# Mixture stages' end: gathered rows added tile by tile between the shared units, slots freed by tile, four sum buffers, no loop on TensorE

## The diff under test

- The slots are freed by tile: `collect(g, t)` adds the four rows of one tile, one behind the other, and counts `used` once for each tile. GpSimd's tile t waits for `used` of tile t - 8, not of the whole group.
- VectorE's order is written anew: in the turn of group g it splits group g + 2, and puts the four tiles of group g - 1 between the two units of group g + 1 and `own_part(g)`. Only the last group's four tiles stand alone at the end.
- Four sum buffers in place of two. The two new ones lie in the part of `big` that held the steps' results, so SyncE waits for the last store of these results before it loads residuals 2 and 3, and loads them ahead of the normalised rows of groups 2 and 3.
- TensorE's loop is gone: for each g it issues `z_turn(g + 2)`, `z_up(g + 1)`, `z_down(g)`, written out. ScalarE's order follows.

```diff
-        xr = big[:, 12 * NT * E1:16 * NT * E1].rearrange("p (b t d) -> p b t d", b=2, d=D)
+        xr = [part.rearrange("p (t d) -> p t d", d=D) for at in (12, 14, 0, 2) for part in (big[:, at * NT * E1:(at + 2) * NT * E1],)]
...
             def residual(g):
-                if g >= 2:
-                    sp.wait_ge(out_stored[g % 2], 16 * (g // 2))
-                sp.dma_start(xr[:, g % 2], xv[:, g * GT:(g + 1) * GT]).then_inc(xs_in[g % 2], 16)
+                if g >= 4:
+                    sp.wait_ge(out_stored[g % 4], 16 * (g // 4))
+                sp.dma_start(xr[g % 4], xv[:, g * GT:(g + 1) * GT]).then_inc(xs_in[g % 4], 16)
...
+            for part in range(2):
+                sp.wait_ge(stored[part], 16 * (COLS // BODY))
+            for g in range(2, 4):
+                residual(g)
             for g in range(2, 4):
                 again(g)
...
-                    sp.wait_ge(used, g + 1)
+                    sp.wait_ge(used, g * GT + GT)
...
-                if g + 2 < NG:
-                    residual(g + 2)
+                if 1 <= g and g + 3 < NG:
+                    residual(g + 3)
...
-                if t >= TAKE and t % GT == 0:
-                    gp.wait_ge(used, (t - TAKE) // GT + 1)
+                if t >= TAKE:
+                    gp.wait_ge(used, t - TAKE + 1)
...
-            for b in range(2):
-                z_turn(b, b, 0)
+            z_turn(0)
+            z_turn(1)
             pe.wait_ge(*lo_done(E1 + SHARED - 1))
-            for b in range(2):
-                z_up(b, b)
-            with pe.Fori(0, NG // 2 - 1) as i:
-                for b in range(2):
-                    z_turn(i * 2 + (b + 2), b, i + 1)
-                    z_down(i * 2 + b, b)
-                for b in range(2):
-                    z_up(i * 2 + (b + 2), b)
-            for b in range(2):
-                z_down(NG - 2 + b, b)
+            z_up(0)
+            for g in range(NG):
+                if g + 2 < NG:
+                    z_turn(g + 2)
+                if g + 1 < NG:
+                    z_up(g + 1)
+                z_down(g)
...
+            def z_unit(g, n):
+                if g < NG:
+                    z_mult(g, n)
+                    z_low(g, n)
+
+            def z_split(g):
+                if g < NG:
+                    for k in range(KC):
+                        split(g, k, zx_hi, pa, zx_lo)
...
-            def collect(g):
-
+            def collect(g, t):
+
+                if not 0 <= g < here:
+                    return
+                n = g * GT + t
                 dve.wait_ge(po_free, g + 2)
+                dve.wait_ge(taken[n % TAKE], 16 * TOPK * (n // TAKE + 1))
                 for k in range(TOPK):
-                    for t in range(GT):
-                        n = g * GT + t
-                        if k == 0:
-                            dve.wait_ge(taken[n % TAKE], 16 * TOPK * (n // TAKE + 1))
-                        last = dve.scalar_tensor_tensor(xr[:, g % 2, t], takes[:, n % TAKE, k], coef[:, n, k:k + 1], xr[:, g % 2, t],
-                                                        ALU.mult, ALU.add)
+                    last = dve.scalar_tensor_tensor(xr[g % 4][:, t], takes[:, n % TAKE, k], coef[:, n, k:k + 1], xr[g % 4][:, t],
+                                                    ALU.mult, ALU.add)
                     if k < TOPK - 1:
                         st.link(last)
                 last.then_inc(used, 1)
...
             for g in range(NG):
-                z_mult(g, 0)
-                z_low(g, 0)
-                z_mult(g, 1)
-                if g % 2 and g + 1 < NG:
-                    for k in range(KC):
-                        split(g + 1, k, zx_hi, pa, zx_lo)
-                z_low(g, 1)
-                if g % 2:
-                    own_part(g - 1)
-                    if g + 1 < NG:
-                        for k in range(KC):
-                            split(g + 2, k, zx_hi, pa, zx_lo)
-                    own_part(g)
-                    for each_g in (g - 1, g):
-                        if each_g < here:
-                            collect(each_g)
+                z_split(g + 2)
+                collect(g - 1, 0)
+                z_unit(g + 1, 0)
+                collect(g - 1, 1)
+                z_unit(g + 1, 1)
+                collect(g - 1, 2)
+                own_part(g)
+                collect(g - 1, 3)
+            for t in range(GT):
+                collect(NG - 1, t)
```

More of the change, by code:

```diff
@@ L793, in moe @@
         stored = [sem("stored0"), sem("stored1")]
-        xs_in = [sem("xs_in0"), sem("xs_in1")]
+        xs_in = [sem(f"xs_in{b}") for b in range(4)]
         xn_in = [sem("xn_in0"), sem("xn_in1")]
@@ L798, in moe @@
         taken = [sem(f"taken{s}") for s in range(TAKE)]
-        used, out_stored = sem("used"), [sem("out_stored0"), sem("out_stored1")]
+        used, out_stored = sem("used"), [sem(f"out_stored{b}") for b in range(4)]
         xv = x_in.rearrange("(t p) d -> p t d", p=P)
@@ L918, in _ @@
                 if g < here:
-                    sp.wait_ge(used, g + 1)
+                    sp.wait_ge(used, g * GT + GT)
                 else:
                     sp.wait_ge(po_free, g + 2)
-                sp.dma_start(ov[:, g * GT:(g + 1) * GT], xr[:, g % 2]).then_inc(out_stored[g % 2], 16)
-                if g + 2 < NG:
-                    residual(g + 2)
-            for part in range(2):
-                sp.wait_ge(out_stored[part], 16 * (NG // 2))
+                sp.dma_start(ov[:, g * GT:(g + 1) * GT], xr[g % 4]).then_inc(out_stored[g % 4], 16)
+                if 1 <= g and g + 3 < NG:
+                    residual(g + 3)
+            for b in range(4):
+                sp.wait_ge(out_stored[b], 16 * (NG // 4))
             if here < NG:
@@ L1055, in z_up, with z_down @@
                     last.then_inc(zh_ready, 1)
-            def z_down(g, b):
+            def z_down(g):
                 pe.wait_ge(zh_lo, g * SHARED + SHARED)
@@ L1064, in z_down @@
                         cols = slice(t * P, (t + 1) * P)
-                        last = mm3(pe, out, z_hh[b][:, n, cols], z_hl[b][:, n, cols], zw_hi[:, c:c + D], zw_lo[:, c:c + D],
+                        last = mm3(pe, out, z_hh[g % 2][:, n, cols], z_hl[g % 2][:, n, cols], zw_hi[:, c:c + D], zw_lo[:, c:c + D],
                                    n == 0, n == SHARED - 1)
@@ L1227, in _ @@
             act.wait_ge(o_ready, TILE_STEPS)
-            for g in range(2):
-                z_turned(g)
+            z_turned(0)
+            z_turned(1)
             for g in range(NG):
-                z_silu(g, 0)
-                z_high(g, 0)
-                z_silu(g, 1)
-                if g % 2 and g + 1 < NG:
+                if g and g + 1 < NG:
                     z_turned(g + 1)
-                z_high(g, 1)
-                if g % 2 and g + 1 < NG:
-                    z_turned(g + 2)
+                for n in range(SHARED):
+                    z_silu(g, n)
+                    z_high(g, n)
         @block.vector
@@ L1490, in _ @@
             dve.wait_ge(factored, 1)
-            for g in range(2):
-                for k in range(KC):
-                    split(g, k, zx_hi, pa, zx_lo)
+            z_split(0)
+            z_split(1)
+            for n in range(SHARED):
+                z_unit(0, n)
             for g in range(NG):
-                z_mult(g, 0)
-                z_low(g, 0)
-                z_mult(g, 1)
-                if g % 2 and g + 1 < NG:
-                    for k in range(KC):
-                        split(g + 1, k, zx_hi, pa, zx_lo)
-                z_low(g, 1)
-                if g % 2:
-                    own_part(g - 1)
-                    if g + 1 < NG:
-                        for k in range(KC):
-                            split(g + 2, k, zx_hi, pa, zx_lo)
-                    own_part(g)
-                    for each_g in (g - 1, g):
-                        if each_g < here:
-                            collect(each_g)
+                z_split(g + 2)
[8 more added lines that the diff above has]
+                collect(NG - 1, t)
 H0, DK0 = 16, 16
```

22 lines of the change are left out of this document (11 added, 11 removed).

## The program it belongs to

```
x = x + 0.5 * _L1_ffn_ref(layernorm(x), gate_w, w1, w2, w3, ws1, ws2, ws3)   # stage d
x = x + _L1_attn_ref(layernorm(x), w_q, w_k, w_v, w_o)                       # stage e
x = x + 0.5 * _L1_ffn_ref(layernorm(x), gate_w, w1, w2, w3, ws1, ws2, ws3)   # stage f

def _L1_ffn_ref(x, ...):
    weights, indices = _gate(xt, gate_w)          # 4 of 16 experts for each token
    c = zeros(T, 16).at[arange(T)[:, None], indices].add(weights)
    h1 = einsum('td,edi->tei', xt, w1); h3 = einsum('td,edi->tei', xt, w3)
    a = silu(h1) * h3
    y = einsum('tei,eid,te->td', a, w2, c)        # the routed experts
    z = silu(xt @ ws1) * (xt @ ws3) @ ws2         # the shared expert, for every token
    return y + z
```

## Where the time went without the edit

| | us |
|---|---|
| median of three timed executions (4214.3 to 4228.52) | 4223.28 |
| the profiled execution, its own time | 4221.2 |
| its span, from the first to the last instruction | 4219.3 |
| end of stage d (from 2283 to 2384) | 101 |
| end of stage f (from 3968.3 to 4219.3) | 251 |
| 128 gathers of stage f: first start, last start | 3973.06, 4188.31 |

### Profiler output for the unedited kernel

How to read it: one execution, slowest core, us unless ns; L and a number is a source line. 1 busy time by engine, 2 the same in 40 slices (tenths; PEclk the granted TensorE clock), 3 DMA queues, 4 the chain that set the end, 5 groups by cost and what they waited for, 6 DMA issues and landing times. The chain is left out here.

```text
span 4219.3 us, 71315 instructions
## 1 busy us (share of the span) xinstructions
PE 3408.0 (81%) x23668; PEld 2582.5 (61%) x23669; DVE 2388.2 (57%) x4826; ACT 2007.5 (48%) x4064; POOL 1204.3 (29%) x1030
## 2 busy tenths in 40 slices
PE   4599948989897379982698699999999999369742
PEld 4499934555554369972597566656656665259732
DVE  4644446656664544437755576676576665775443
ACT  1566624444443266653444365565565555344310
POOL 2154321121211134532464022022112200246554
PEclk6699978999997589995799899999999999579976
DMA  3243220000002143424355301011001100435542
GB/s 124 92 108 89 34 63 6 17 17 26 17 16 96 42 131 81 89 32 140 104 167 151 130 26 31 3 30 31 24 9 31 32 6 1 145 106 169 159 126 86
DMA packets 209034, 293.92 MB, mean 70 GB/s; under 512 B 32992, under 2 KB 170208, under 8 KB 208480
## 3 DMA queue, kind: packets, MB, share of 16 engines
q1 hardware_dynamic: 155744, 176.32, 12.6%
q0 software_dynamic: 52992, 113.82, 11.5%
HBM read 193.20 MB, written 96.86 MB: 69 GB/s over the span
## 5 line engine op out<-in xcount | busy, mean ns | idle before, releaser
L2456 ACT ACTIVATE e_prob<-e_s_ps,e_small 128x512 f32<-128x512 f32 x512 | 346.9, 684 | 174.3 <-PE e_t_ps L2346 90.3
L2592 DVE TENSOR_REDUCE e_small<-e_s_ps 128x2 f32<-128x1024 f32 x256 | 313.1, 1224 | 137.7 <-PE e_s_ps L2333 130.3
L1864 ACT ACTIVATE b_pt<-b_t_ps 128x1024 f32<-128x1024 f32 (+3 forms) x256 | 180.8, 706 | 311.1 <-PE b_t_ps L1796 310.1
L2547 POOL TENSOR_TENSOR e_wide<-e_small,const 128x512 f32<-128x512 f32 x64 | 66.6, 1041 | 774.6 <-DVE e_small L2681 774.6
L2346 PE MATMUL e_t_ps<-const,e_prob 128*128 128x128 f32 x2048 | 270.0, 274 | 9.8 <-ACT e_pt L2445 6.1
L2367 PE MATMUL e_z_ps<-e_pt,e_v 128*64 128x512 f32 x1024 | 275.5, 617 | 0.4 <-DVE e_zf L2688 0.4
L2346 PEld LDWEIGHTS e_t_ps<-const,e_prob 128*128 128x128 f32 x2048 | 235.2, 141 | 56.5 <-issue 21.8
L2047 DVE TENSOR_REDUCE b_small<-b_s_ps 128x2 f32<-128x1024 f32 (+3 forms) x256 | 209.8, 820 | 84.9 <-PE b_s_ps L1775 80.8
L2598 DVE COPY e_pt<-e_t_ps 128x512 f32<-128x512 f32 x256 | 175.5, 685 | 70.4 <-PE e_t_ps L2346 64.6
L692 DVE TENSOR_TENSOR ae_h_lo<-ae_hid,ae_h_hi 128x512 fp32r<-128x512 f32 x128 | 88.7, 693 | 205.9 <-ACT ae_h_hi L639 183.8
L692 DVE TENSOR_TENSOR ce_h_lo<-ce_hid,ce_h_hi 128x512 fp32r<-128x512 f32 x128 | 88.6, 693 | 206.0 <-ACT ce_h_hi L639 182.8
(11 more groups left out here) (779 smaller groups left out, 11223.6 us busy)
## 6 DMA issues: line engine op xcount, KB each, us to landing
o_rows_dram<-d_big SPq DMA_DIRECT2D x36, 512.0 KB
o_rows_dram<-f_big SPq DMA_DIRECT2D x36, 512.0 KB
ae_raw<-w_dram SPq DMA_DIRECT2D x16, 1024.0 KB
ce_raw<-w_dram SPq DMA_DIRECT2D x16, 1024.0 KB
d_big<-x_dram SPq DMA_DIRECT2D x16, 512.0 KB, 8.9
f_big<-x_dram SPq DMA_DIRECT2D x16, 512.0 KB, 9.2
d_raw<-m_dram SPq DMA_DIRECT2D x54, 128.0 KB, 3.4
f_raw<-m_dram SPq DMA_DIRECT2D x54, 128.0 KB, 3.4
```

The costliest lines, as they stand in the source:

```text
L1864: act.activation(pt[:, kt % 2, a, :, 0:width], t_ps[:, :, 0:width], ACT.Exp).then_inc(p_ready, 1)
L2456: act.activation(prob[:, at], s_ps[:, at], ACT.Exp, bias=nmx[:, at:at + 1], accum_out=sums[:, buf, h * QT + s:h * QT + s + 1]).then_inc(p_ ...
L2592: dve.tensor_reduce(nmx[:, at:at + 2], s_ps[:, at:at + 2], AX.X, ALU.max, negate=True).then_inc(mx_ready, 1)
```

## On the chip

The changed kernel's median is 4174.4 us (four runs, 4171.9 to 4179.6) against 4224.1 for the kernel before, measured beside it. The forecast was 4188, in a range from 4138 to 4220: right in direction, inside the range, and too small a gain. From profiled execution to profiled execution (4221.2 to 4176.9) it is 44.3 us where 33 were forecast.

The account below looks back on a forecast made before the run. Stage f's end was taken as a chain of waits, with TensorE's counts late while GpSimd issues gathers. From 4221.2 us, -20.4 - 12.5 - 1 + 1 = -33 gave 4188 us, range 4138 to 4220.

Parts of the forecast that it names:

- The late counts: Stage f: while GpSimd issues gathers, TensorE's counts reach other engines late, all about 4.5 us after the gathers stop.
- Term 1: GpSimd's pauses in stage f: four in place of three, 33.3 us in place of 53.7, -20.4 (bounds -28 and -4).
- Term 2: Stage f's tail behind the last gather: 17.5 us in place of 30.0, -12.5 (bounds -17 and -1.6).
- Term 3: Stage d's end: tiles between units gain up to 4.7 us, later rows cost some 2.5; -1 (bounds -4 and +3).
- Term 4: TensorE's written-out code, some 450 instructions a stage brought in once: +1 us (bounds 0 and 2).
- rival D: Stage f: each freed tile's gathers hold counts back again, 24 tiles each with a pause; +127, 4348 us; chance 0.12.
- At nothing: Priced at zero: four sum buffers, since in stage f the residual's wait ends long before the late count of `z_down`.
- B: Stage f: the counts are no longer late and GpSimd never pauses; 4143 us; chance 0.13.
- C: Stage f: VectorE frees only three or four tiles before a late count, eight pauses eat the gain; 4220 us; chance 0.13.
- The rule on ports: VectorE's two-input collects contend with GpSimd's SBUF reads: at worst 67 us on GpSimd's chain, no gain left; trace disagreed.

Follow-up runs that it names:

- paced kernel: The changed kernel with a GpSimd subtraction of 128 x 256 ahead of each of stage f's 128 gathers; 4228.0 us (one run).

## Afterwards

### Why the prediction came out as it did

**The late counts: right about the cause, wrong about when they come.** Without indirect gathers, or with plain loads, the counts are in time. The forecast let them all come 4.5 us after a run's last gather. It was 4.6 in the first pause (4013.61 to 4018.21), and 2.2 and 4.4 ahead of the last two (silu at 4074.01 and 4129.90). But other counts came in the middle of a run, late, one after the other. Two pairs from the changed kernel, TensorE's last matmul and the instruction that waits for it:

```profile
3987.90 0.39 PE L62 MATMUL f_pt<-f_xh,f_zw_lo 128*128 128x512 f32 x1
4001.28 0.60 ACT L1177 ACTIVATE f_s<-f_pt 128x512 f32<-128x512 f32 x1 [10.66 <-remote]
...
4035.89 0.28 PE L62 MATMUL f_po<-f_zw_hi,f_hl 128*128 128x256 f32 x1
4049.47 1.42 DVE L1454 SCALAR_TENSOR_TENSOR f_big<-f_po,f_big 128x256 f32<-128x256 f32 x4 [4.41 <-remote]
```

The silu comes 13.0 us after its half of `z_up`, in a run that goes on to 4013.61; `own_part(2)` comes 13.3 us after `z_down(2)`, in a run that goes on to 4064.68. The kernel before had shown it: `own_part(0)` starts at 4009.90, and the last gather of its run ends at 4027.97 - 13.94 = 4014.03. So VectorE can add on during a run, only more slowly.

**Term 1, the pauses: right in kind, near in size.** Forecast 33.3 in place of 53.7, measured 28.4. The first was 9.44 against 9.3, ended by one late `own_part`, one split and one tile of 2.04 (2.1 forecast). There were four, as forecast, but that is luck in part: they came after 8, 16, 17 and 26 tiles, not after 8, 15, 23 and 31, and the second was short. The gathers took 2.7 back: they cost 127.7 us in place of 124.75. With this the term is -22.6, for -20.4. Not foreseen: much of the unnamed wait moved from `own_part` to ScalarE's silu (50.0 us).

**Term 2, the tail: mis-sized.** -12.5 was forecast, -21.7 measured (30.0 to 8.3). The forecast put the fourth pause behind tile 31, let the last counts come only after the last gathers, and so left nine tiles to add. The last pause came behind tile 26, so the last run was six tiles, and the counts came during it: `own_part(7)` waited 0.65 and started at 4157.56, 9.1 us before the last gather ended. VectorE, which needs some 14 us a group where gathers take 20, caught up, and one tile was left when the last rows came. The bound that I gave for this case, -17, took off the late counts but not the tiles. So 9 of the 11 us by which the forecast fell short lie in this one term.

**Term 3, stage d: near in sum, its loss mis-sized.** Stage d's end grew by 0.4 us (-1 forecast). The sign that was to show a failure is there: `z_turn(2)` waits 5.6 us for its rows. With the rows ahead the end is 4.5 us shorter than before, close to the 4.7 that tiles between the units were to gain; the late rows then cost some 4.9, not 2.5. No row showed the 1.5 that was put down to shared queues.

**Term 4: right.** Putting TensorE's loop back or out changed nothing that can be measured (+1 forecast).

**Readings that were wrong.** The columns of the earlier trace rows are TensorE, its weight loads, VectorE, ScalarE and GpSimd. So in stage f's end 96.8 is VectorE's, 79.6 the weight loads' and 28.2 ScalarE's, and in the 19.4 us of stage d VectorE is busy for 10.65, not nearly full. No term used these. In rival D, 24 x 0.28 is too long for `z_down(0)`, whose matmuls start each 0.12 us; the argument stands, since ScalarE took a half of `z_up` on time at 3979.96, 6.9 us after the first gather.

**At nothing:** the four buffers, as the kernel with two shows.

**The rivals.** B needed counts in time: they were not, with or without the loop. C needed eight pauses and D nine or more: there were four. D's mechanism, that one tile's four gathers hold the counts back again, fits one place: tile 16's gathers stand alone between two pauses, and the silu behind the second takes a half of `z_up` that TensorE had ended at 4047.13 only at 4074.01.

**The rule on ports.** The Trainium skill, "SBUF — State Buffer", section "Who interferes with whom", would have VectorE's collects contend with GpSimd's reads. Beside gathers it is worth little: the mean gather went from 975 to 998 ns, 2.95 us in all, not 67. Beside a GpSimd instruction that computes, the rows agree with it: in the paced kernel four collects took 3.43 us next to subtractions, and 2.04 when GpSimd had finished.

**Where the gain is.** By the ratios the order on VectorE and TensorE alone brings some 30 us, slots by tile alone 4, both together 43; the 9 that are missing come only when both are there. The order is what lets VectorE add tiles while other counts are late, and so ends the stage with one tile left rather than 32 adds.

### What to carry to other kernels

When an engine that waits names no releaser, compare the end of the work it needs with the start of the wait's end: here TensorE had finished up to 28 us earlier, and the cause was GpSimd, for which TensorE does not wait in this stage's end. More buffers ahead of such a cause can make it worse: twelve slots cost 24 us here, since a longer burst holds more back. A shorter first burst, or gathers 0.3 us further apart, cost nothing here and gained nothing. Read a wait that is put down to issue against the program too: two of them here were waits for a slot and for rows. And size the tail by who is ahead at the end: half of this gain lay there, behind the last gather.

### What the runs showed of the hardware

- Indirect gathers of 128 rows of 1 KB, each 1.26 us, beside matmuls: TensorE's counts reach ScalarE and VectorE up to 28 us late (3989.40 to 4017.61 in the kernel before). In the first run of the changed kernel the lateness grows from count to count, 3.1, 13.0 and 23.7 us (taken at 3988.64, 4001.28 and 4018.21), and the last of them comes 4.6 us after the last gather. TensorE itself slows too: in the changed kernel `z_down(0)`'s matmuls go out each 0.12 us until 3990.4, then each 0.7 to 1.4, with nothing named ahead of them.

```profile
3990.40 0.28 PE L61 MATMUL f_po<-f_zw_lo,f_hh 128*128 128x256 f32 x1
3990.71 0.28 PE L62 MATMUL f_po<-f_zw_hi,f_hl 128*128 128x256 f32 x1
3992.13 0.28 PE L60 MATMUL f_po<-f_zw_hi,f_hh 128*128 128x256 f32 x1 [1.14 <-issue]
3993.52 0.38 PE L61 MATMUL f_po<-f_zw_lo,f_hh 128*128 128x256 f32 x1 [1.11 <-issue]
```

- With a small GpSimd instruction between the gathers, one each 1.5 us, none of this is left, and plain loads at twice the bytes a second don't cause it. Whether it is the distance or the instruction between them (or GpSimd's wait for it) that does it, and what a distance between 1.26 and 1.5 us would give, was not tried. An estimate: at 1.4, 128 gathers would take 179 us, and the same tail of 8 would end the stage some 14 us earlier than the changed kernel does (201.9), if the counts still came in time. Why a gather holds back an engine that does not wait for it stays open.
